# Cross attention and routing: one row a token, the routed rows normalised by ScalarE, GpSimd's work spread over the steps

**Trace summary.** How to read it: one execution, slowest core, us unless ns; L and a number is a source line. 1 busy time by engine, 2 the same in 40 slices (tenths; PEclk the granted TensorE clock), 3 DMA queues, 4 the chain that set the end, 5 groups by cost and what they waited for, 6 DMA issues and landing times. The chain is left out here.

```text
span 1645.9 us, 52961 instructions
## 1 busy us (share of the span) xinstructions
PE 1407.7 (86%) x17084; PEld 1202.6 (73%) x17084; DVE 1359.9 (83%) x3955; ACT 1271.9 (77%) x3882; POOL 1091.5 (66%) x1507
## 2 busy tenths in 40 slices
PE   4788899973999999999999999999999818999970
PEld 3677777752788888788878788878887706888860
DVE  4479999984899999998899899988998736888876
ACT  1358888873999999898889889988998705666654
POOL 1268877754666677787778778777787564666660
PEclk8979999986999999999999999999999958999995
DMA  4445544300000000000000000000000013232219
GB/s 142 154 140 192 194 164 171 122 1 16 19 12 12 12 23 20 19 21 18 15 18 22 16 18 21 21 18 13 22 16 7 16 33 86 82 86 80 78 37 306
DMA packets 99737, 101.42 MB, mean 62 GB/s; under 512 B 15304, under 2 KB 81131, under 8 KB 99456
## 3 DMA queue, kind: packets, MB, share of 16 engines
q1 hardware_dynamic: 82496, 78.43, 14.8%
q0 software_dynamic: 8640, 16.87, 2.9%
q10 hardware_dynamic: 8448, 4.20, 0.9%
HBM read 39.32 MB, written 56.83 MB: 58 GB/s over the span
## 5 line engine op out<-in xcount | busy, mean ns | idle before, releaser
L1226 ACT ACTIVATE c_p<-bank,c_nmax 128x128 f32<-128x128 f32 x1024 | 365.8, 388 | 37.0 <-DVE c_nmax L1076 36.9
L1013 POOL TENSOR_TENSOR c_p<-c_p,c_rden 128x512 f32<-128x512 f32 x256 | 266.8, 1042 | 134.6 <-DVE c_rden L1086 131.8
L1226 ACT ACTIVATION_READ_ACCUMULATOR c_p<-bank,c_nmax 128x1 f32 x1024 | 232.2, 228 | 0.0
L1397 POOL DMA_INDIRECT moe_outputs<-e_y,e_rows x142 | 151.5, 1067 | 93.6 <-DVE e_y L1426 55.6
L1076 DVE TENSOR_REDUCE c_nmax<-bank 128x4 f32<-128x512 f32 x256 | 174.2, 681 | 41.9 <-PE bank L114 37.2
L112 PE MATMUL bank<-c_kvT,qk_fused 128*128 128x128 f16 x1024 | 189.9, 223 | 4.3 <-ACT c_kvT L1205 3.6
L1293 PE MATMUL bank<-const,c_p 128*128 128x128 f32 x1024 | 156.5, 275 | 39.8 <-DVE c_pT1rest L1097 36.5
L113 PE MATMUL bank<-c_kvT,qk_fused 128*128 128x128 f16 x1024 | 189.6, 222 | 0.0
L114 PE MATMUL bank<-c_kvT,qk_fused 128*128 128x128 f16 x1024 | 189.3, 222 | 0.0
L1465 ACT ACTIVATE e_h<-bank,moe_b 128x256 f32<-128x256 f32 x284 | 118.0, 466 | 64.4 <-PE bank L114 63.1
L1054 POOL DMA_INDIRECT moe_slots<-r_rows,r_pos x128 | 131.5, 1028 | 35.6 <-issue 35.6
(11 more groups left out here) (318 smaller groups left out, 5924.0 us busy)
## 6 DMA issues: line engine op xcount, KB each, us to landing
moe_slots<-slot_fill SPq DMA_DIRECT2D x66, 516.0 KB, 5.6
e_rows<-moe_slots SPq DMA_DIRECT2D x71, 129.0 KB, 2.2
f_z<-moe_outputs SPq DMA_DIRECT2D x32, 256.0 KB, 5.0
x<-in_x SPq DMA_DIRECT2D x16, 256.0 KB, 3.1
a_ctx<-in_ctx SPq DMA_DIRECT2D x32, 128.0 KB, 3.3
moe_stage<-in_L_ffn_W SPq DMA_DIRECT2D x16, 256.0 KB, 3.2
c_rows<-in_ctx SPq DMA_DIRECT2D x128, 32.0 KB, 2.0
c_rows<-x SPq DMA_DIRECT2D x128, 32.0 KB, 1.8
```

The source lines that it names most:

```text
L1013: pool.tensor_tensor(pr[r % 4][:], pr[r % 4][:], rep(rden[r % 4][:], 2, P), ALU.mult).then_inc(m["pn"], 1)
L1226: last = act.activation(pr[r % 4][:, h, :], SB[r % 2][:, P * h:P * h + P], ACT.Exp, bias=nmax[r % 4][:, h:h + 1], accum_out=den[r % 4][:, ...
L1397: pool.indirect_dma_start(s.z, bass.IndirectOffsetOnAxis(ap=xr[t % XBUF][:, h, 2 * D:ROW].bitcast(U32), axis=0), ys[t % YBUF][:, h, :], No ...
```

**Old kernel.**

| | before |
|---|---|
| median of 3 runs | 1644.33 us (1641.0 to 1645.11) |
| profiled execution, span | 1645.9 us |
| busy, whole span | PE 86%, DVE 83%, ACT 77%, POOL 66% |
| cross attention with routing, about | 330 to 1330 us |
| experts, about | 1390 to 1580 us |
| 1400 to 1500 us, busy of 100 | PE 98.61, DVE 82.52, ACT 68.36, POOL 67.61 |

**Task.**

```python
x = x + _L0_xattn_ref(_layernorm(x), ctx_1024, ctx_1024, ...)
x = x + _L0_ffn_ref(_layernorm(x), ...)
x = x + _L1_xattn_ref(ctx_1024, _layernorm(x), ...)      # 16 heads, softmax over context and latents
x = x + _L1_ffn_ref(_layernorm(x), ...)                  # 8 experts, 2 a token

def _L1_ffn_ref(x, Wg, bg, W1, b1, W2, b2):
    gate_scores = jax.nn.softmax(x @ Wg + bg, axis=-1)
    topk_scores, topk_idx = jax.lax.top_k(gate_scores, TOP_K)
    topk_scores = topk_scores / (jnp.sum(topk_scores, axis=-1, keepdims=True) + 1e-08)
    combine_w = jnp.einsum('bsk,bske->bse', topk_scores, onehot)
    for e in range(NUM_EXPERTS):
        h = jax.nn.gelu(x @ W1[e] + b1[e])
        y = h @ W2[e] + b2[e]
        output = output + y * combine_w[..., e:e + 1]
```

**Modification.**

- A token has one row in `r_rows` in place of two; both scatters read it. The row carries the token's number and its first choice, each as a float32 (a row is 520 bytes, was 516), and the expert stage works out for each tile on VectorE where the result belongs: the token's number plus one if the tile's expert isn't the first choice.
- The high part is copied once (ScalarE), the low part subtracted once (GpSimd, two steps later than before).
- `r_xn` is computed by ScalarE at step 32 in place of VectorE at step 30; GpSimd makes the bias for it.
- GpSimd's four operations on the keys are split over two steps, and the reciprocal root of the attention norm comes one step later.
- The experts' loads wait for the result's addition instead of for its scatter.

```diff
-            pool.memset(s.fill[:, :, 0:ROW // 2 - 1], 0)
-            pool.memset(s.fill[:, :, ROW // 2 - 1:ROW // 2], 1 << 30)
+            pool.memset(s.fill[:, :, 0:D], 0)
+            pool.memset(s.fill[:, :, D:D + 1].bitcast(F32), float(1 << 30))
+            pool.memset(s.fill[:, :, D + 1:D + 2], 0)
...
-        rows = sb("r_rows", [P, 2, GT, ROW], F16)
+        r_nb = sb("r_shift", [P, GT])
+        rows = sb("r_rows", [P, GT, ROW], F16)
...
-        AT_STATS, AT_RSTD, AT_KVN, AT_KV, AT_KVT, AT_G, AT_S, AT_PN, AT_PT, AT_O, AT_W, AT_X3 = 15, 14, 12, 11, 7, 6, 3, 2, 0, -1, -5, -9
+        AT_STATS, AT_RSTD, AT_KVN, AT_KV, AT_KVT, AT_G, AT_S, AT_PN, AT_PT, AT_O, AT_W, AT_X3 = 15, 13, 12, 11, 7, 6, 3, 2, 0, -1, -5, -9
         ROUTE_STATS = 14
-        ROUTE_RSTD, ROUTE_XN, ROUTE_XT, ROUTE_LOGITS, ROUTE_TOP, ROUTE_INDEX, ROUTE_MASK = 27, 30, 34, 38, 39, 42, 43
-        ROUTE_HIGH, ROUTE_LOW, ROUTE_STEP, ROUTE_BASE, ROUTE_POS = 44, 45, 45, 46, 47
+        ROUTE_RSTD, ROUTE_XN, ROUTE_XT, ROUTE_LOGITS, ROUTE_TOP, ROUTE_INDEX, ROUTE_MASK = 27, 32, 34, 38, 39, 42, 43
+        ROUTE_HIGH, ROUTE_LOW, ROUTE_STEP, ROUTE_BASE, ROUTE_POS = 44, 47, 45, 46, 47
+        AT_KV_LOW = AT_KV - 1
         ROUTE_SCATTER = (48, 50, 51, 52, 54, 55, 56, 58)
...
                     pool.tensor_tensor(kvs[r][:, 0, :, :], kv[r][:], s.ln_b[:], ALU.add)
-                    pool.drain()
+                if t := tile(i, k, AT_KV_LOW):
+                    v, r, _ = t
                     pool.tensor_tensor(kv[r][:], kv[r][:], s.ln_b[:], ALU.add)
                     pool.drain()
                     pool.tensor_tensor(kvs[r][:, 1, :, :], kv[r][:], kvs[r][:, 0, :, :], ALU.subtract).then_inc(m["kv"], 1)
                 if (g := group(i, k, ROUTE_RSTD)) is not None:
                     pool.wait_ge(mr["stats"], GT * (g + 1))
                     pool.tensor_tensor(r_rstd[:], r_mv[:, :, 1], s.eps[:, 0:GT], ALU.add)
+                    pool.tensor_tensor(r_nb[:], zero[:, 0, :], r_mv[:, :, 0], ALU.subtract)
                     pool.drain()
-                    pool.tensor_tensor(r_rstd[:], r_rstd[:], s.mhalf[:, 0:GT], ALU.pow).then_inc(mr["rstd"], 1)
+                    pool.tensor_tensor(r_rstd[:], r_rstd[:], s.mhalf[:, 0:GT], ALU.pow)
+                    pool.drain()
+                    pool.tensor_tensor(r_nb[:], r_nb[:], r_rstd[:], ALU.mult).then_inc(mr["rstd"], 1)
                 if (g := group(i, k, ROUTE_LOW)) is not None:
                     pool.wait_ge(mr["row_high"], g + 1)
-                    for c in range(2):
-                        last = pool.tensor_tensor(rows[:, c, :, D:2 * D], r_xn[:], rows[:, c, :, 0:D], ALU.subtract)
-                    last.then_inc(mr["row_done"], 1)
+                    pool.tensor_tensor(rows[:, :, D:2 * D], r_xn[:], rows[:, :, 0:D], ALU.subtract).then_inc(mr["row_done"], 1)
...
-                                            rows[:, c, j, :], None).then_inc(scattered, 16)
+                                            rows[:, j, :], None).then_inc(scattered, 16)
...
-                if (g := group(i, k, ROUTE_XN)) is not None:
-                    dve.wait_ge(mr["rstd"], g + 1)
-                    wait(dve, mr["row_done"], g)
-                    for j in range(GT):
-                        last = dve.tensor_scalar(r_xn[:, j, :], s.xg(g)[:, j, :], r_mv[:, j, 0:1], r_rstd[:, j:j + 1], ALU.subtract, ALU.mult)
-                    last.then_inc(mr["xn"], 1)
...
                     wait(dve, scattered, 128 * g)
-                    dve.tensor_scalar(dest, dest, 2 * GT, None, ALU.add)
+                    dve.tensor_scalar(dest, dest, float(2 * GT), None, ALU.add)
+                    dve.tensor_copy(first_choice, ix[:, :, 0:1])
...
                 if (g := group(i, k, ROUTE_HIGH)) is not None:
-                    act.wait_ge(mr["xn"], g + 1)
                     wait(act, scattered, 128 * g)
-                    for c in range(2):
-                        last = act.activation(rows[:, c, :, 0:D], r_xn[:], ACT.Copy)
-                    last.then_inc(mr["row_high"], 1)
+                    act.activation(rows[:, :, 0:D], r_xn[:], ACT.Copy).then_inc(mr["row_high"], 1)
+                if (g := group(i, k, ROUTE_XN)) is not None:
+                    act.wait_ge(mr["rstd"], g + 1)
+                    wait(act, mr["row_done"], g)
+                    for j in range(GT):
+                        last = act.activation(r_xn[:, j, :], s.xg(g)[:, j, :], ACT.Identity, bias=r_nb[:, j:j + 1], scale=r_rstd[:, j:j + 1])
+                    last.then_inc(mr["xn"], 1)
...
-ROW = 2 * D + 2
+ROW = 2 * D + 4
...
+    to = [sb(f"e_to{n}", [P, 2], U32) for n in range(YBUF)]
...
-                    sp.wait_ge(y_out[old % YBUF], 32 * (old // YBUF + 1))
+                    sp.wait_ge(m["y_done"], old + 1)
...
-                    pool.indirect_dma_start(s.z, bass.IndirectOffsetOnAxis(ap=xr[t % XBUF][:, h, 2 * D:ROW].bitcast(U32), axis=0), ys[t % YBUF][:, h, :], None,
+                    pool.indirect_dma_start(s.z, bass.IndirectOffsetOnAxis(ap=to[t % YBUF][:, h:h + 1], axis=0), ys[t % YBUF][:, h, :], None,
...
+                choice, token = (xr[t % XBUF][:, :, 2 * D + at:2 * D + at + 2].bitcast(F32).rearrange("p h w -> p (h w)") for at in (2, 0))
+                dve.scalar_tensor_tensor(to[t % YBUF][:], choice, expert[:, t:t + 1], token, ALU.not_equal, ALU.add)
```

More of the change, by code:

```diff
@@ L895, in _, with cross_attention @@
             walk(pe, 0, LAST, 2, LO, HI, step)
-def cross_attention(nc, s, ctx_in, picks, tab):
+def cross_attention(nc, s, ctx_in, picks, tab, expert):
     sem = s.sem
@@ L953, in cross_attention @@
         tx = sb("r_tx", [P, 72])
-        dest = rows[:, :, :, 2 * D:ROW].bitcast(I32).rearrange("p k j w -> p k (j w)")
+        dest, first_choice = (rows[:, :, 2 * D + at:2 * D + at + 2].bitcast(F32) for at in (0, 2))
         block = ctx.enter_context(nc.Block())
@@ L1153, in step @@
                     dve.tensor_tensor(crun[:], crun[:], picked[:], ALU.add)
-            dve.tensor_scalar(dest, s.dst_rows.rearrange("p (k t) -> p k t", k=2)[:, :, 0:GT], float(-2 * GT), None, ALU.add)
+            dve.tensor_scalar(dest, s.dst_rows[:, 0:GT].unsqueeze(2), float(-2 * GT), None, ALU.add)
             dve.tensor_copy(crun[:], s.count0)
@@ L1184, in _ @@
             dve.tensor_scalar(tab[:, 0, :], te[:], float(EXPERTS - 1), None, ALU.min)
+            dve.tensor_scalar(expert[:], te[:], float(EXPERTS - 1), None, ALU.min)
             dve.drain()
@@ L1359, in attend_and_route @@
         tab = sb("d_table", [P, 2, 72], I32)
-        cross_attention(nc, s, ctx_in, picks, tab)
+        expert = sb("d_expert", [P, 72])
+        cross_attention(nc, s, ctx_in, picks, tab, expert)
         with ExitStack() as ctx2:
             sb2 = lambda name, shape, dt=F32: ctx2.enter_context(nc.sbuf_tensor(name, shape, dt))
-            apply_experts(nc, s, m, x_in, y_out, sb2, s.wts, tab, picks, gate)
+            apply_experts(nc, s, m, x_in, y_out, sb2, s.wts, tab, expert, picks, gate)
         with ExitStack() as ctx2:
@@ L1366, in attend_and_route, with apply_experts @@
             combine(nc, s, m, z_in, sb2, gate, out)
-def apply_experts(nc, s, m, x_in, y_out, sb, wts, tab, picks, gate):
+def apply_experts(nc, s, m, x_in, y_out, sb, wts, tab, expert, picks, gate):
     xr = [sb(f"e_rows{n}", [P, 2, ROW], F16) for n in range(XBUF)]
```

**Forecast.** The prediction took TensorE to set the pace in cross attention except for one stall a group. 15 groups x 4.4 us made 66 us at most; a third off left 45 us gain, so 1598 us, range 1577 to 1628.

**Outcome.** New time over old: 0.973, so faster.

| | before | after |
|---|---|---|
| median of 4 runs | 1643.95 us (1641.0 to 1645.11) | 1599.93 us (1596.58 to 1603.44) |
| profiled execution, span | 1645.9 us | 1596.6 us |
| first Exp of cross attention | 417.3 us | 413.4 us |
| last transpose of its last step | 1307.4 us | 1262.0 us |
| first activation of the experts | 1366.6 us | 1316.5 us |

The ratio is 0.973 (95% interval 0.971 to 0.976). Of the 49.3 us between the two profiled executions, 3.9 us had gone by before the first Exp, 41.5 us lie in the 256 steps (890.1 against 848.6 us), 4.7 us in the drain of the routing behind them; from the experts to the end the new kernel took 0.8 us longer (280.1 against 279.3 us). These are one execution of each; the medians are 44.0 us apart.

A forecast was written before the change was run, and what follows sets the result against it.

The forecast's parts named there:

- The main cause: Cross attention, once a group: VectorE waits 1.45 us for GpSimd's low-part subtractions, 2.20 us, and TensorE's transposes come 2.84 us late.
- VectorE's 1.64 us as part of the stall: VectorE's normalised rows, 1.64 us after the 1.45 us wait: together 3.1 us delaying maximum, Exp and normalisation.
- a sum too large in three places: Cross attention: fifteen groups wait for an earlier group's row and lose about 4.4 us each, 66 us at most.
- the 1.6 us for the clock: TensorE's clock after the stall: 0.84 in that stretch, giving away 0.16 of 10 us, 1.6 us a group.
- the third: Taken off the gain, leaving 45 us: ScalarE (52.8 us a group or less) and TensorE (52.3) leave gaps; GpSimd's heavy step remains.
- The strongest way to be slower: ScalarE's four activations delay its next copies; TensorE stalls with clock drops, 5.4 us a group against 4.4, 1660 us; slower 0.04.
- The experts: Expert stage: the small VectorE operation for each tile is hidden behind TensorE, and the longer rows cost nothing visible.

**Why the prediction was right, and which terms of it were off.**

Forecast were 1598 us; 1599.93 us were measured, 44 us less than before (ratio 0.973, 0.971 to 0.976).

**The main cause.** In the kernel before, VectorE waited once in each of thirteen groups of sixteen steps, about 1.45 us, for the low parts that GpSimd was still subtracting. The maxima on either side of that place started 6.0 us apart, and ScalarE stood still for 2.5 us before the next Exp:

```profile
797.51 0.68 DVE L1076 TENSOR_REDUCE c_nmax<-bank 128x4 f32<-128x512 f32 x1
...
803.51 0.66 DVE L1076 TENSOR_REDUCE c_nmax<-bank 128x4 f32<-128x512 f32 x1
```

```profile
804.21 0.37 ACT L1226 ACTIVATE c_p<-bank,c_nmax 128x128 f32<-128x128 f32 x1 [2.50 <-DVE c_nmax L1076]
```

The normalisation of the probabilities and TensorE's transposes followed late in turn, and TensorE's weight loads waited up to 2.9 us, 37.5 us in all. With one number changed in the kernel before, so that VectorE normalises two steps later, the wait is gone and the kernel takes 1600.84 us: the whole gain, with every operation of before still there. Moved the other way by one step, the wait is 4.0 us, the stall 4.9 us, and the kernel takes 1683.07 us. Those two runs show that the gain is one of order and not of work removed.

**The wait is not all of it; the place counts too.** With the normalisation one step later in place of two there is no wait for the low parts either, and the kernel took 1617.25 us: VectorE counts the group before in the same step, and its maxima were 5.13 us apart. With the maxima no more than 4.2 us apart, TensorE's waits for the probabilities were 3.8 us or less in all and the times 1597 to 1602 us. The order isn't perfect: with the keys' work spread alone the longest distance was 4.52 us and the time 1619.84 us, more than with one row alone (4.84 us, 1611.34 us). There two long distances follow each other. The first, 4.52 us, holds a small operation that took 0.94 us in place of 0.16 beside GpSimd's subtraction; the second, 4.41 us, holds the normalisation. Together they make 8.93 us, against 8.37 us over two with one row alone. That two in a row cost more than one was not tested, and the kernel that normalises one step later (8.30 us over two, 1617.25 us) doesn't fit this order.

**The step that failed: VectorE's 1.64 us as part of the stall.** The prediction added the wait of 1.45 us and the four operations of 1.64 us and said that both have to leave VectorE's path. They need not: normalising on VectorE, two steps later, with all else of the change, took 1600.0 us, as the change does. There the four operations took 1.11 us. Even in their old step, with one row and the keys' work spread, the kernel took 1604.4 us. Moving the operations to ScalarE is worth nothing; they fit where nothing else of the routing stands.

**The size of the gain: a sum too large in three places, and a discount that fit by luck.** The prediction had fifteen groups that lose 4.4 us each, 2.84 us of standing and 1.6 us of clock, 66 us, and took a third off. Two groups of the kernel before and one after, from maximum to maximum (stretch, its length, busy of PE, PEld, DVE, ACT, POOL, clock, DMA share, GB/s):

```profile
851.28:907.10 55.82, 52.82 (x723) 45.74 (x721) 52.00 (x143) 51.41 (x185) 44.31 (x58) 1.00 0.06 19
907.10:964.48 57.38, 54.38 (x723) 47.06 (x721) 51.48 (x143) 51.65 (x185) 44.20 (x58) 0.97 0.07 18
```

```profile
831.18:884.73 53.55, 52.76 (x721) 45.88 (x721) 50.90 (x141) 51.99 (x187) 43.31 (x59) 1.00 0.07 20
```

Both groups of before hold one stall of 2.8 us. The first had a clock of 1.00 and took 2.2 us more than the 53.6 us of the mean group after, not 2.84: TensorE was idle 3.0 us in it, and is still idle 0.8 us in the group after. The second, with a clock of 0.97, took 1.5 us more again, so the 1.6 us for the clock were well sized. But thirteen groups had the stall and not fifteen, and the clock fell in nine of them. 13 times 2.2 and 9 times 1.5 make 42 us, beside the 41.5 us measured in the steps of one execution of each kernel.

**The reason given for the third was wrong.** It was said to be ScalarE, close to TensorE in load. Its load was rightly bounded (52.8 us a group at most, 51.99 measured), but it cost nothing that shows: freed of the four activations (191.03 busy of 200 us in place of 193.84), the kernel took 1600.0 us. TensorE, busy 98.6%, isn't shown to be the pace alone either: four transposes more a group cost nothing that could be measured (1600.47 us), and 9% of its matmuls left out gave 10 us, not 73. In the profiled execution of that run the steps were as long as with all matmuls, 3.36 us from 700 to 1100 us; 4.9 us of gain lay in the first 48 steps, before the first group's rows are scattered. After the change three engines are at 95 to 99%, and relieving ScalarE or TensorE by itself paid less than 1%; which chain of waits holds the step at 3.35 us is not settled.

**One row a token** was worth something only as a remedy for the wait: with the other parts of cross attention in their old place it took the wait from 1.45 to 0.3 us and the time to 1611.34 us. **The keys' work spread** may have a price: with one row a token and VectorE normalising at step 32, the kernel took 1595.62 us with the keys' work together and 1600.0 us with it spread. The first has a ratio of 0.971 (0.969 to 0.973) to before, against 0.973 (0.971 to 0.976) for the change: the intervals overlap, so that it beats the change isn't shown.

**The strongest way to be slower** was that ScalarE's activations hold up its next copies, with a clock drop each time, 1660 us. Small waits of that kind exist after the change (TensorE for the copied keys, up to 0.7 us a group), but the clock stayed at 1.00, and moving the activations away didn't shorten the kernel. **The experts** were said to be unmoved: 279.3 us to the end before, 280.1 after, with the small operation a tile that VectorE gained.

**What to carry to other kernels.**

Where every engine walks the same steps in program order, look for the engine whose critical operation comes at the most uneven distance (here the maximum, 6.0 us once a group against a mean of 3.56), and ask which work of another stage stands in between. Move that first: a step number that takes a wait out can be worth as much as removing the work. Before moving work to another engine, try it two steps later on its own; and where three engines are over 95% busy, as here, don't count on a small relief or a small load on one of them to show. When a loss is multiplied by a count, count in the trace how often it happens, each part of it by itself.

**What the runs showed of the hardware.**

**VectorE's operations stretched beside GpSimd's long ones.** The same normalisation of 128x128 float32 took 0.33 to 0.34 us with no long operation of GpSimd beside it, and over 1 us at the most. In the kernel with VectorE normalising at step 31 four of them took 1.83 us, and GpSimd's power operation and its next product lie beside them:

```profile
791.04 0.71 POOL L1024 TENSOR_TENSOR c_rstd<-c_rstd,minus_half 128x2 f32<-128x2 f32 x1
791.09 1.83 DVE L1128 TENSOR_SCALAR r_xn<-x,r_rstd,r_shift 128x128 f32 x4
791.72 1.11 POOL L1014 TENSOR_TENSOR c_p<-c_p,c_rden 128x512 f32<-128x512 f32 x1
```

and that line's statistics over this stretch, 780 to 860 us (duration in ns, least, median, most):

```profile
L1128 DVE TENSOR_SCALAR r_xn<-x,r_rstd,r_shift x8: 334/338/1062, 791.1 to 846.4; 128x128 f32 x8
```

The three that started beside the power operation took 0.34 us each. The fourth started at 791.85 us, 0.13 us into the product of 128x512, and took 1.06 us, to 0.08 us after the product's end. In the change all 23 of the keys' normalisations that ran beside that product from 700 to 1100 us took 0.68 to 1.09 us and ended 0.08 to 0.09 us behind it; the 37 others took 0.33 to 0.34 us. Their mean was 0.368 us with the keys' work together and VectorE normalising at step 32, and 0.532 us in the change, where the spread had put them under the product. The Trainium skill's GPSIMD Engine Reference, section Key points, says that GpSimd shares its SBUF interfaces with VectorE, and that VectorE's instructions in a two-port performance mode or with two SBUF inputs contend with it. The traces agree in that these operations from SBUF to SBUF stretch beside GpSimd's product while VectorE's maxima, which read PSUM, had a mean of 0.675 to 0.682 us in every run; in which mode the one-input operations ran, no run here shows.

**The clock after a stall.** In the stretch in which TensorE was busy 7.31 of 10 us the granted clock was 0.84, part of it at the lower of its two levels (1.2 and 2.4 GHz), with a stall of 2.84 us before. Of the thirteen groups with such a stall nine had a mean clock of 0.97 and four of 1.00, as in the two groups of 57.38 and 55.82 us above. In the kernels whose longest wait for the probabilities was 1.2 to 1.7 us (the keys' work spread alone, one row a token alone, VectorE normalising at step 31) the windows of 700 to 1100 us show 1.00 throughout.
